# A graph network on one core: the list that steers TensorE's products is packed into one 32-bit word a product

## The chip, the cores and the metric

The kernel runs on one core of a Trainium2 chip. The metric is the device time of one execution, in microseconds (us). The engines of a core are TensorE (PE in the profile, with its weight loads as PEld), VectorE (DVE), ScalarE (ACT), GpSimd (POOL) and SyncE (SP); each takes its instructions from a sequencer of its own. In the profile an engine's name with a q (PEldq, ACTq) stands for what the sequencer does itself: register arithmetic, register loads, waits.

## The reference

Two stages on a graph of 50000 nodes and 25000 edges, with 64 features, in float32:

```python
h = relu(layernorm(x))
x = x + L0(h, edge_attr)      # msg = h[src] + edge_attr; mean of msg over dst; two linear layers with batch norm
h = relu(layernorm(x))
x = x + L1(h)                 # three layers, each:
#   out1 = mean over dst of (h @ lin1.T)[src];  out2 = mean over src of (h @ lin2.T)[dst]
#   h = relu(h @ root.T + b + out1 + out2)
# and the final product over the four h side by side
```

The segment means (a sum of edge messages by node, divided by the node's count) are what this change touches.

## The kernel before

Nodes are laid on 128 partitions times 400 tiles (a tile is one node on each partition), edges are sorted by tile into 196 chunks of 128. A chunk can hold edges of several tiles, so the sums are made by 595 pairs of chunk and tile: for each pair VectorE builds a 128x128 one-hot matrix (`Pairs.match`, L722, eight in one instruction) and TensorE multiplies it with the chunk's 64 columns of messages and adds the result to the tile's place in PSUM (`Pairs.add`, L742). Which chunk and which place belong to a pair depends on the data: the kernel computes a list on VectorE (`sorted_tables`, L499 to L511), and TensorE's sequencer loads eight pairs of it at a time (L731) into registers. Eight pairs are called a step here; there are 75 steps in one pass over the edges.

There are seven such passes: one in `first_edges` (the tiles are named `edges_...`, list `msg_first_list`), and two in each of three calls of `layer_steps` (tiles `layer_...`, list `kept_list`). One step of a pass in TensorE's queue is: the register load of 18 values, a wait for the step's one-hot matrices and two waits whose values stand in registers, and eight times a register instruction that turns two list values into addresses, followed by the matmul. A float32 matmul shows as two LDWEIGHTS and two MATMUL rows, so a step has 16.

Beside the steps TensorE has other work, in an order written out in the code:

- `first_edges`: in 49 of the 75 steps, ahead of the load, four rank products (`Rank.prefix`, L290 and L294), each of which waits for VectorE's answer to the one before.
- First pass of a layer: from step 25 (LAG) on, four products of 256 columns with the root weights (L901) follow the eight pairs.
- Second pass of a layer: from step 25 on four transposes (L912) follow the pairs, and from step 28 on also four products (L930; L924 with 128 columns in the last layer), whose results VectorE copies out (L980, L987). VectorE does that copy of the step before ahead of the one-hot matrices of this step: `keep_products(n - LAG - 4)` stands before `pr.match(dve, 1, n)`.

Of the kernel before, what the change touches and what calls it, by code (L numbers as in the profile page):

```python
# [16 lines left out]
I32 = mybir.dt.int32  # L17
U16 = mybir.dt.uint16
ALU = mybir.AluOpType
# [4 lines left out]
D = 64  # L24
N = 50000
E = 25000
C = 196
B = 4
CG = C // B
# [4 lines left out]
G = T // J  # L34
# [5 lines left out]
STEP = 8  # L40
STEPS = (PAIRS + STEP - 1) // STEP
WIDE = STEPS * STEP
# [4 lines left out]
BANKS = 4  # L47
# [11 lines left out]
class Chain:  # L59
# [5 lines left out]
    def add(self, ins):  # L65
        self.n += 1
        ins.then_inc(self.sem, 1)
        return self.n
# [349 lines left out]
def sorted_tables(nc, k, so, d, rows_of):  # L418
# [4 lines left out]
    with Scope(nc, "tables") as s:  # L423
# [26 lines left out]
        v = s.sem("v")  # L450
# [8 lines left out]
        with nc.Block() as block:  # L459
# [6 lines left out]
            def _(dve):  # L466
# [36 lines left out]
                ch.link(nc.vector.tensor_scalar(tile_i[:, :], tile_i[:, :], 1 + d * G, None, ALU.add))  # L503
                ch.link(nc.vector.tensor_scalar(fours_i[:, :], chunk_i[:, :], 2, None, ALU.logical_shift_right))
                ch.link(nc.vector.tensor_scalar(fours_i[:, :], fours_i[:, :], 1 + d * CG, None, ALU.add))
                for to, width in ((k.list[:, d], D), (so.first_list, W_ROW))[0:2 - d]:
                    ch.link(nc.vector.tensor_scalar(starts_i[:, :], chunk_i[:, :], width, None, ALU.mult))
                    nc.vector.tensor_copy(to[:, :, 0:STEP], by_step(ring_i[:, :]))
                    nc.vector.tensor_copy(to[:, :, STEP:2 * STEP], by_step(starts_i[:, :]))
                    nc.vector.tensor_copy(to[:, :, 2 * STEP], by_step(fours_i[:, :])[:, :, STEP - 1])  # L510
                    ch.link(nc.vector.tensor_copy(to[:, :, 2 * STEP + 1], by_step(tile_i[:, :])[:, :, STEP - 1]))  # L511
# [181 lines left out]
class Pairs:  # L693
# [30 lines left out]

    def add(self, t, d, n, msg, list_of):

        hot = d * HOTS + n
        if n % (STEP // 8) == 0:
            i = n // (STEP // 8)
            why = "places, chunks and counts are clamped or bounded where the list is made"  # L730
            _, at = self.nc.values_load_multi_w_load_instructions(list_of[0:1, i, :], engines=[t.engine], min_val=0, max_val=msg.shape[1], skip_runtime_bounds_check_because=why)  # L731
            within = lambda v, low, high: self.nc.s_assert_within(v, low, high, skip_runtime_bounds_check_because=why)
            self.places = [within(v, 0, (8 * BANKS - 1) * D) for v in at[0:STEP]]
            self.chunks = [within(v, 0, msg.shape[1] - msg.shape[1] // C) for v in at[STEP:2 * STEP]]
            waits = [within(v, 1, 2 * max(CG, G)) for v in at[2 * STEP:]]
            t.wait_ge(self.arrived, waits[0])
            t.wait_ge(self.free, waits[1])
        t.wait_ge(self.hot, hot + 1)
        for q in range(8):
            if 8 * n + q < PAIRS:  # L740
                place, chunk = self.places[8 * n % STEP + q], self.chunks[8 * n % STEP + q]
                add = self.nc.tensor.matmul(self.ring[:, bass.ds(place, D)], self.oh[:, hot % 3, q, :], msg[:, bass.ds(chunk, D)], start=False, stop=True, skip_group_check=True)  # L742
                if q % 4 == 3 or 8 * n + q == PAIRS - 1:
                    add.then_inc(self.done, 1)
# [814 lines left out]
class Kept:  # L1559


    def __init__(self, s):
# [6 lines left out]
        self.list = s.sb("list", [1, 2, STEPS, 2 * STEP + 2], U16)  # L1569
# [27 lines left out]
def build(nc, a, out):  # L1597
    with Scope(nc, "kept") as s:
# [8 lines left out]
        with Scope(nc, "early") as e:  # L1607
# [8 lines left out]
            with Scope(nc, "msg") as m:  # L1616
                own = m.sb("own", [P, C, W_ROW])
                so.first_list = m.sb("first_list", [1, STEPS, 2 * STEP + 2], U16)
                sorted_tables(nc, k, so, 0, own)
                first_edges(nc, k, so, h_tab, own, mean_tab)  # L1620
# [28 lines left out]
```

## Time and profile before

| | us |
|---|---|
| median of 3 runs | 5122.12 (5119.95 to 5134.97) |
| the profiled execution, its own time | 5125.46 |
| its span in the trace | 5123.1 |
| PE busy | 3548.6 (69% of the span) |
| PEld busy | 2636.9 (51%) |
| DVE busy | 2450.5 (48%) |
| POOL busy | 1992.6 (39%) |
| ACT busy | 1174.9 (23%) |

Register instructions are not counted as busy, so a time in which TensorE's sequencer loads or computes registers shows as idle time of PE and PEld, with the releaser "issue" when nothing else that the profile knows ended the wait. The costliest groups are the pair products (L742, 1313.0 us in the layers and 273.2 us in the first pass) and GpSimd's gathers (L767, 1259.2 us). No engine is busy over 70%. MATMUL rows overlap (one begins while the one before still runs), so the pace of TensorE is read from the starts.

### The profile page before, as it was taken

What the parts mean: (1) busy time and instruction counts of PE and PEld (TensorE: products, weight loads), DVE (VectorE), ACT (ScalarE), POOL (GpSimd) and SP (SyncE); (2) the same over time, 40 slices, a digit from 0 to 9 for tenths busy, and PEclk for the clock granted to TensorE, in tenths of its full rate; (3) what the DMA queues carried; (4) which work ended last, traced back from release to release, by engine and by line L of the source; (5) the groups of instructions that cost most, each with busy time, mean ns of one, the idle gap of its engine ahead of it and who ended that gap; (6) DMA issues with size and microseconds to landing.
All of it is one profiled execution on the core that took longest, in us unless ns stands there. A gap on an engine that the chain in (4) does not pass through costs nothing. (4 is left out here: it accounts for less than half of the span.)

```text
span 5123.1 us, 56829 instructions
## 1 busy us (share of the span) xinstructions
PE 3548.6 (69%) x14649; PEld 2636.9 (51%) x14649; DVE 2450.5 (48%) x5075; ACT 1174.9 (23%) x3754; POOL 1992.6 (39%) x1771
## 2 busy tenths in 40 slices
PE   6613346666699978567767777677777777776777
PEld 1200034444444346466666665666666656666666
DVE  9929844333333678624542444255334432552344
ACT  0002101111121447322222221222222212222222
POOL 0007758820000037577573001766720037577000
PEclk9855555555555988757765777587657765775666
DMA  0004322210244569515541333165323432562243
GB/s 18 19 20 138 118 73 38 36 27 19 72 142 116 126 175 328 192 33 162 184 123 40 132 136 129 28 190 185 89 62 131 140 105 61 181 193 63 79 117 96
DMA packets 317979, 552.51 MB, mean 108 GB/s; under 512 B 89101, under 2 KB 89419, under 8 KB 317627
## 3 DMA queue, kind: packets, MB, share of 16 engines
q1 hardware_dynamic: 228155, 471.47, 28.0%
q0 software_dynamic: 78400, 52.30, 6.1%
q10 hardware_dynamic: 11200, 25.91, 1.9%
q8 instruction: 121, 1.98, 0.2%
q14 instruction: 103, 0.84, 0.1%
HBM read 267.89 MB, written 281.55 MB: 107 GB/s over the span
## 5 line engine op out<-in xcount | busy, mean ns | idle before, releaser
L742 PE MATMUL layer_ps_ring<-layer_msg,layer_oh 128*128 x7140 | 1313.0, 361 | 768.5 <-DVE layer_oh L722 399.2
L767 POOL DMA_INDIRECT layer_msg<-m_tab,kept_other x1176 | 1259.2, 1071 | 1364.4 <-POOLq L93 884.2
L742 PEld LDWEIGHTS layer_ps_ring<-layer_msg,layer_oh 128*128 128x128 f32 x7140 | 1248.8, 270 | 900.4 <-issue 896.0
L752 ACT ACTIVATE layer_mean<-layer_ps_ring,kept_inv 128x64 f32<-128x64 f32 x2400 | 525.1, 330 | 2282.1 <-PE layer_ps_ring L742 2273.7
L722 DVE TENSOR_TENSOR layer_oh<-kept_lanes,kept_match 128x1024 f32<-128x1024 f32 x450 | 547.4, 1219 | 656.7 <-PE layer_ps_ring L742 656.7
L337 POOL DMA_INDIRECT sorted<-early_pay,early_spot x196 | 204.8, 1045 | 856.6 <-POOLq L93 797.1
L742 PE MATMUL edges_ps_ring<-msg_own,edges_oh 128*128 x1190 | 273.2, 424 | 253.5 <-issue 205.9
L742 PEld LDWEIGHTS edges_ps_ring<-msg_own,edges_oh 128*128 128x128 f32 x1190 | 259.4, 330 | 277.7 <-issue 277.7
L767 POOL DMA_INDIRECT msg_own<-h_tab,early_other x196 | 323.4, 1650 | 105.9 <-issue 58.9
L337 POOL DMA_INDIRECT sorted<-attr_attr,early_spot x196 | 193.7, 988 | 431.0 <-POOLq L93 371.6
L980 DVE COPY layer_m<-layer_ps_w 128x512 f32<-128x512 f32 x200 | 137.9, 691 | 393.1 <-PE layer_ps_w L930 388.8
L930 PE MATMUL layer_ps_w<-kept_wt,layer_rows_t 128*128 128x256 f32 x800 | 301.1, 543 | 1.1 <-DVE layer_m L980 0.9
L303 DVE SCALAR_TENSOR_TENSOR edges_junk<-early_iota,early_tile,edges_ps_rank 128x400 f32<-128x400 f32 x196 | 123.3, 630 | 297.9 <-PE edges_ps_rank L290 295.1
L930 PEld LDWEIGHTS layer_ps_w<-kept_wt,layer_rows_t 128*128 128x128 f32 x800 | 214.0, 280 | 43.1 <-issue 2.8
L752 ACT ACTIVATE edges_mean<-edges_ps_ring,kept_inv 128x64 f32<-128x64 f32 x400 | 87.5, 330 | 642.8 <-PE edges_ps_ring L742 642.8
L901 PE MATMUL layer_ps_w<-kept_wt,layer_turned_in 128*128 128x256 f32 x600 | 231.9, 555 | 0.0
L957 DVE TENSOR_TENSOR layer_y<-layer_ps_w,layer_y 128x256 f32<-128x256 f32 x150 | 62.8, 419 | 324.0 <-PE layer_ps_w L901 324.0
L217 PE MATMUL ln_ps_count<-ln_oh_tile,ln_oh_lane 128*128 128x400 f16 x196 | 85.8, 514 | 143.5 <-DVE ln_oh_tile L212 143.4
L1228 PE MATMUL mix_ps_z<-mix_turn_sb,early_w 64*128 64x500 f32 x200 | 184.8, 1074 | 0.0
L901 PEld LDWEIGHTS layer_ps_w<-kept_wt,layer_turned_in 128*128 128x128 f32 x600 | 165.3, 289 | 31.7
L755 ACT COPY layer_ps_ring<-layer_zeros 128x512 f32<-128x512 f32 x300 | 176.8, 589 | 9.4
L901 PE MATMUL layer_ps_t<-kept_wt,layer_turned_in 128*128 128x256 f32 x600 | 176.7, 447 | 0.0
(248 smaller groups left out, 4247.8 us busy)
## 6 DMA issues: line engine op xcount, KB each, us to landing
layer_y<-y_tab SPq DMA_DIRECT2D x200, 256.0 KB, 3.9
m_tab<-layer_m SPq DMA_DIRECT2D x100, 512.0 KB, 3.9
layer_turned_in<-t_tab SPq DMA_DIRECT2D x150, 256.0 KB, 3.8
y_tab<-layer_y SPq DMA_DIRECT2D x150, 256.0 KB
z_tab<-layer_mean SPq DMA_DIRECT2D x150, 256.0 KB, 2.3
layer_z<-z_tab SPq DMA_DIRECT2D x150, 256.0 KB, 3.0
m_tab<-fin_m SPq DMA_DIRECT2D x50, 512.0 KB
t_tab<-layer_rows_t SPq DMA_DIRECT2D x100, 256.0 KB, 3.0
```

The source lines that it names most:

```text
L217: self.nc.tensor.matmul(self.ps[i % 2][:, 0:T], self.oh_lane[:, i, :], self.oh_tile[:, i, :], start=not past(g, 1) and i < 2, stop=isinsta ...
L303: self.nc.vector.scalar_tensor_tensor(out=self.junk[:, i, :], in0=self.so.iota[:, 0:T], scalar=self.so.tile[:, self.d, c], in1=self.ps[i % ...
L337: self.nc.gpsimd.indirect_dma_start(out=self.so.tables[self.d], out_offset=bass.IndirectOffsetOnAxis(ap=self.so.spot[:, c:c + 1], axis=0), ...
L722: self.nc.vector.tensor_tensor(self.oh[:, at % 3], self.k.lanes[:, :].unsqueeze(1).to_broadcast([P, 8, P]), self.k.match[:, d, 8 * n:8 * n ...
L742: add = self.nc.tensor.matmul(self.ring[:, bass.ds(place, D)], self.oh[:, hot % 3, q, :], msg[:, bass.ds(chunk, D)], start=False, stop=Tru ...
L752: last = self.nc.scalar.activation(to[:, j * D:(j + 1) * D], self.ring[:, bank + j * D:bank + (j + 1) * D], ACT.Copy, scale=self.k.inv[:, ...
L755: self.nc.scalar.copy(self.ring[:, bank:bank + 512], self.zeros[:, :]).then_inc(self.free, 1)
L767: self.nc.gpsimd.indirect_dma_start(out=to(q), out_offset=None, in_=table, in_offset=bass.IndirectOffsetOnAxis(ap=index(q), axis=0), **({" ...
L901: at = nc.tensor.matmul(two[g % 2][:, q * 4 * D:(q + 1) * 4 * D], turned_in[:, g % AHEAD, q * P:(q + 1) * P], k.root(layer), start=True, s ...
L930: at = nc.tensor.matmul(ps_w[:, q * 4 * D:(q + 1) * 4 * D], rows_t[:, g % 3, q * P:(q + 1) * P], k.lin(layer + 1), start=True, stop=True)
L980: nc.vector.tensor_copy(m[:, g % 3, h * 512:(h + 1) * 512], ps_w[:, h * 512:(h + 1) * 512]).then_inc(m_kept, 1)
L1228: nc.tensor.matmul(ps_z[h][:, 0:H * Q], k.w1[:, :], tn.sb[:, s % 2, h * H * Q:(h + 1) * H * Q], start=True, stop=True).then_inc(made, 1)
```

## The change

The list becomes one int32 a pair. Bits 6 to 10 hold the tile's place in the ring of PSUM banks (a multiple of 64), bits 11 and up the first column of the chunk, and in the last two words of a step the low six bits hold the two counts that the sequencer waits for. TensorE's sequencer loads eight words a step and takes them apart.

```diff
-                ch.link(nc.vector.tensor_scalar(tile_i[:, :], tile_i[:, :], 1 + d * G, None, ALU.add))
+                nc.vector.tensor_tensor(by_step(ring_i[:, :])[:, :, STEP - 2], by_step(ring_i[:, :])[:, :, STEP - 2], by_step(tile_i[:, :])[:, :, STEP - 1], ALU.bitwise_or)
                 ch.link(nc.vector.tensor_scalar(fours_i[:, :], chunk_i[:, :], 2, None, ALU.logical_shift_right))
-                ch.link(nc.vector.tensor_scalar(fours_i[:, :], fours_i[:, :], 1 + d * CG, None, ALU.add))
+                ch.link(nc.vector.tensor_tensor(by_step(ring_i[:, :])[:, :, STEP - 1], by_step(ring_i[:, :])[:, :, STEP - 1], by_step(fours_i[:, :])[:, :, STEP - 1], ALU.bitwise_or))
                 for to, width in ((k.list[:, d], D), (so.first_list, W_ROW))[0:2 - d]:
                     ch.link(nc.vector.tensor_scalar(starts_i[:, :], chunk_i[:, :], width, None, ALU.mult))
-                    nc.vector.tensor_copy(to[:, :, 0:STEP], by_step(ring_i[:, :]))
-                    nc.vector.tensor_copy(to[:, :, STEP:2 * STEP], by_step(starts_i[:, :]))
-                    nc.vector.tensor_copy(to[:, :, 2 * STEP], by_step(fours_i[:, :])[:, :, STEP - 1])
-                    ch.link(nc.vector.tensor_copy(to[:, :, 2 * STEP + 1], by_step(tile_i[:, :])[:, :, STEP - 1]))
+                    ch.link(nc.vector.tensor_scalar(starts_i[:, :], starts_i[:, :], 11, None, ALU.logical_shift_left))
+                    ch.link(nc.vector.tensor_tensor(to[:, :], starts_i[:, :], ring_i[:, :], ALU.bitwise_or))
...
+    def within(self, value, top):
+        return self.nc.s_assert_within(value, 0, top, skip_runtime_bounds_check_because="clamped where the list is made")
...
-            _, at = self.nc.values_load_multi_w_load_instructions(list_of[0:1, i, :], engines=[t.engine], min_val=0, max_val=msg.shape[1], skip_runtime_bounds_check_because=why)
-            within = lambda v, low, high: self.nc.s_assert_within(v, low, high, skip_runtime_bounds_check_because=why)
-            self.places = [within(v, 0, (8 * BANKS - 1) * D) for v in at[0:STEP]]
-            self.chunks = [within(v, 0, msg.shape[1] - msg.shape[1] // C) for v in at[STEP:2 * STEP]]
-            waits = [within(v, 1, 2 * max(CG, G)) for v in at[2 * STEP:]]
-            t.wait_ge(self.arrived, waits[0])
-            t.wait_ge(self.free, waits[1])
+            _, self.at = self.nc.values_load_multi_w_load_instructions(list_of[0:1, STEP * i:STEP * (i + 1)], engines=[t.engine], min_val=0, max_val=(1 << 25) - 1, skip_runtime_bounds_check_because=why)
+            t.wait_ge(self.arrived, (self.at[STEP - 1] & 63) + (1 + d * CG))
+            t.wait_ge(self.free, (self.at[STEP - 2] & 63) + (1 + d * G))
...
-                place, chunk = self.places[8 * n % STEP + q], self.chunks[8 * n % STEP + q]
+                packed = self.at[8 * n % STEP + q]
+                place = self.within(packed & ((8 * BANKS - 1) * D), (8 * BANKS - 1) * D)
+                chunk = self.within(packed >> 11, msg.shape[1] - msg.shape[1] // C)
...
-        self.list = s.sb("list", [1, 2, STEPS, 2 * STEP + 2], U16)
+        self.list = s.sb("list", [1, 2, WIDE], I32)
```

TensorE's queue in the first pass of a layer, before: a step begins with the load of its 18 values, and one register instruction (ISA) stands ahead of each matmul.

```order
L731 TENSOR_LOAD kept_list
L742 ISA
L742 MATMUL layer_ps_ring<-layer_msg,layer_oh 128x64
L742 ISA
L742 MATMUL layer_ps_ring<-layer_msg,layer_oh 128x64
L742 ISA
L742 MATMUL layer_ps_ring<-layer_msg,layer_oh 128x64
```

The same place now:

```order
L731 TENSOR_LOAD kept_list
L732 REGISTER_ALU x2
L733 REGISTER_ALU x2
L740 ISA
L740 REGISTER_ALU
L740 ISA
L740 MATMUL layer_ps_ring<-layer_msg,layer_oh 128x64
L740 ISA
L740 REGISTER_ALU
L740 ISA
L740 MATMUL layer_ps_ring<-layer_msg,layer_oh 128x64
```

A step has four register instructions more ahead of its first pair, and each pair has three instead of one. The ISA rows are fused register instructions. The one before has four operations (multiply, add, multiply, add). Of the two now the first has three (a divide by 2048, into which the shift by 11 is built, multiply, add), the second two (multiply, add); the REGISTER_ALU between them is the AND. Nothing else moves on this queue, and the waits stand ahead of the same matmul as before.

VectorE's queue where the list is made in the second call, for `kept_list`, before:

```order
L500 TENSOR_SCALAR tables_tile_i<-tables_tile_i 1x600
L501 TENSOR_SCALAR tables_ring_i<-tables_ring_i 1x600
L503 TENSOR_SCALAR tables_tile_i<-tables_tile_i 1x600
L504 TENSOR_SCALAR tables_fours_i<-tables_chunk_i 1x600
L505 TENSOR_SCALAR tables_fours_i<-tables_fours_i 1x600
L507 TENSOR_SCALAR tables_starts_i<-tables_chunk_i 1x600
L508 CAST kept_list<-tables_ring_i 1x75x8
L509 CAST kept_list<-tables_starts_i 1x75x8
L510 CAST kept_list<-tables_fours_i 1x75
L511 CAST kept_list<-tables_tile_i 1x75
```

And now:

```order
L499 TENSOR_SCALAR tables_tile_i<-tables_tile_i 1x600
L500 TENSOR_SCALAR tables_ring_i<-tables_ring_i 1x600
L502 TENSOR_TENSOR tables_ring_i<-tables_ring_i,tables_tile_i 1x75
L503 TENSOR_SCALAR tables_fours_i<-tables_chunk_i 1x600
L504 TENSOR_TENSOR tables_ring_i<-tables_ring_i,tables_fours_i 1x75
L506 TENSOR_SCALAR tables_starts_i<-tables_chunk_i 1x600
L507 TENSOR_SCALAR tables_starts_i<-tables_starts_i 1x600
L508 TENSOR_TENSOR kept_list<-tables_starts_i,tables_ring_i 1x600
```

Two instructions on 600 values and four casts are gone, two short ORs, a shift and an OR on 600 values are new.

## Rows read from the trace of the kernel before

**Rows 1.** The page: the span.
```profile
span 5123.1 us, 56829 instructions
```

**Rows 2.** Line L731, whole span: count, duration ns min/median/max, first and last start.
```profile
L731 PEldq TENSOR_LOAD <-kept_list x450: 4250/4272/6034, 2171.5 to 5103.3; - x150
L731 PEldq TENSOR_LOAD <-msg_first_list x75: 4250/4267/4750, 692.1 to 1364.5; - x75
```

**Rows 3.** Line L748, ScalarE's load of one value and its three comparing operations.
```profile
L748 ACTq TENSOR_LOAD <-kept_full x350: 272/279/884, 683.2 to 5098.6; - x175
L748 ACTq FUSED_REGOPS  x350: 147/147/178, 683.7 to 5098.9; - x175
```

**Rows 4.** Lines L742 and L216, register instructions of TensorE's sequencer.
```profile
L742 PEldq FUSED_REGOPS  x4165: 55/55/65, 696.8 to 5108.9; - x199
L216 PEldq ALU_OP  x240: 32/32/42, 31.8 to 602.0; - x120
L216 PEldq FUSED_REGOPS  x60: 46/46/51, 33.0 to 597.9; - x60
```

**Rows 5.** Lines L1220 and L55 in 1420.5 to 1421, neighbours in TensorE's queue.
```profile
L1220 PEldq ALU_OP  x1: 32/32/32, 1420.6 to 1420.6; - x1
...
L55 PEldq ALU_OP  x1: 36/36/36, 1420.7 to 1420.7; - x1
```

**Rows 6.** Line L742 in 2248 to 2249.2, and line L731 in 2243 to 2306.
```profile
L742 PEldq FUSED_REGOPS  x8: 55/55/55, 2248.1 to 2249.1; - x8
...
L731 PEldq TENSOR_LOAD <-kept_list x12: 4251/4254/4259, 2243.7 to 2304.9; - x12
```

**Rows 7.** Line L731 in 2350 to 2600, 2830 to 3140 and 4830 to 5080.
```profile
L731 PEldq TENSOR_LOAD <-kept_list x40: 4252/4884/5413, 2348.0 to 2594.6; - x40
...
L731 PEldq TENSOR_LOAD <-kept_list x40: 4265/5452/5812, 2828.6 to 3133.2; - x40
...
L731 PEldq TENSOR_LOAD <-kept_list x37: 4250/4254/4927, 4830.1 to 5075.8; - x37
```

**Rows 8.** One stretch: length, busy of PE, PEld, DVE, ACT, POOL; PEclk, DMA.
```profile
2830.00:3140.00 310.00, 234.46 (x1116) 199.64 (x1115) 148.55 (x200) 63.18 (x243) 0.00 (x0) 0.77 0.38 133
```

**Rows 9.** Timeline of PE in 966 to 984: start, length, work, idle before.
```profile
971.32 3.67 PE L742 MATMUL edges_ps_ring<-msg_own,edges_oh 128*128 x16 [4.05 <-issue]
977.21 3.67 PE L742 MATMUL edges_ps_ring<-msg_own,edges_oh 128*128 x16 [2.21 <-DVE edges_oh L722]
980.67 0.54 PE L290 MATMUL edges_ps_rank<-edges_rank_oh,early_below 128*128 128x400 f16 x1
...
983.53 0.51 PE L294 MATMUL edges_ps_rank<-edges_rank_oh,early_upto 128*128 128x400 f16 x1
```

**Rows 10.** Waits in 2830 to 3140.
```profile
PE layer_ps_ring L742 <- DVE layer_oh L722: 44.5, 29, 1.8
PE layer_ps_ring L742 <- issue: 31.1, 11, 3.1
```

**Rows 11.** Timeline of PE, two steps of the second pass.
```profile
2861.31 3.73 PE L930 MATMUL layer_ps_w<-kept_wt,layer_rows_t 128*128 128x256 f32 x8
2864.83 0.68 PE L912 MATMUL layer_ps_t<-kept_ident,layer_mean 128*128 128x128 f32 x4
2867.15 2.55 PE L742 MATMUL layer_ps_ring<-layer_msg,layer_oh 128*128 x16 [1.64 <-DVE layer_oh L722]
...
2898.69 1.99 PE L742 MATMUL layer_ps_ring<-layer_msg,layer_oh 128*128 x16 [1.68 <-DVE layer_oh L722]
2900.52 1.95 PE L930 MATMUL layer_ps_w<-kept_wt,layer_rows_t 128*128 128x256 f32 x8
2902.30 0.60 PE L912 MATMUL layer_ps_t<-kept_ident,layer_mean 128*128 128x128 f32 x4
2905.96 3.67 PE L742 MATMUL layer_ps_ring<-layer_msg,layer_oh 128*128 x16 [3.06 <-issue]
```

**Rows 12.** Line L508, VectorE writing one part of a list.
```profile
L508 DVE CAST kept_list<-tables_ring_i x2: 765/766/766, 666.5 to 2157.1; 1x600 uint16<-1x600 int32 x2
```

More of the change, by code:

```diff
@@ L17 @@
 I32 = mybir.dt.int32
-U16 = mybir.dt.uint16
 ALU = mybir.AluOpType
@@ L729, in add @@
             i = n // (STEP // 8)
-            why = "places, chunks and counts are clamped or bounded where the list is made"
-            _, at = self.nc.values_load_multi_w_load_instructions(list_of[0:1, i, :], engines=[t.engine], min_val=0, max_val=msg.shape[1], skip_runtime_bounds_check_because=why)
-            within = lambda v, low, high: self.nc.s_assert_within(v, low, high, skip_runtime_bounds_check_because=why)
-            self.places = [within(v, 0, (8 * BANKS - 1) * D) for v in at[0:STEP]]
-            self.chunks = [within(v, 0, msg.shape[1] - msg.shape[1] // C) for v in at[STEP:2 * STEP]]
-            waits = [within(v, 1, 2 * max(CG, G)) for v in at[2 * STEP:]]
-            t.wait_ge(self.arrived, waits[0])
-            t.wait_ge(self.free, waits[1])
+            why = "places and chunks are clamped where the list is made"
+            _, self.at = self.nc.values_load_multi_w_load_instructions(list_of[0:1, STEP * i:STEP * (i + 1)], engines=[t.engine], min_val=0, max_val=(1 << 25) - 1, skip_runtime_bounds_check_because=why)
+            t.wait_ge(self.arrived, (self.at[STEP - 1] & 63) + (1 + d * CG))
+            t.wait_ge(self.free, (self.at[STEP - 2] & 63) + (1 + d * G))
         t.wait_ge(self.hot, hot + 1)
@@ L1617, in build @@
                 own = m.sb("own", [P, C, W_ROW])
-                so.first_list = m.sb("first_list", [1, STEPS, 2 * STEP + 2], U16)
+                so.first_list = m.sb("first_list", [1, WIDE], I32)
                 sorted_tables(nc, k, so, 0, own)
```

## Prediction

> **What bounds the kernel now.** I read the page, then TensorE's sequencer, because no engine is busy for more than 70% and TensorE idles with the releaser "issue". The span is 5123.1 us [rows 1]. The reader is to see four things.
>
> First, the load of 18 list values blocks the sequencer for 4.25 us, 525 times (450 and 75) [rows 2]: 525 times 4.25 is 2231 us in which nothing can be issued; TensorE only works off what was issued before.
>
> Second, where a step has nothing but its eight pairs (the first 25 steps of each pass in a layer), the sequencer is the whole period. Twelve loads start between 2243.7 and 2304.9, so 61.2 / 11 = 5.56 us a step, of which 4.25 is the load and about 1.3 the rest [rows 6]. The eight register instructions of a step start between 2248.1 and 2249.1, so about 133 ns a pair: 55 for the instruction and 78 until the next, with the matmul in it [rows 6].
>
> Third, with more work in a step it differs by pass. In the first pass of a layer the period is (2594.6 - 2348.0) / 39 = 6.32 us; in the second pass (3133.2 - 2828.6) / 39 = 7.81; in the last pass of all (5075.8 - 4830.1) / 36 = 6.83 [rows 7].
>
> Fourth, in the second pass the load is mostly not what is waited for. Of 40 steps 29 wait for VectorE's one-hot matrices, at 1.3 to 1.8 us, and 11 for issue, at up to 3.1 us [rows 10]. That is a ring: pair products, L930, VectorE's copy of its result, then the one-hot matrices, then the next pair products. On it stand, in a step at TensorE's higher clock, 1.83 us from the first pair to L930, 1.78 to L912 and, where VectorE ends the wait, 2.32 from L912 to the next pair [rows 11]; 5.93 in all. At the lower clock it is 3.46 (16 passes of a pair product end to end, 3.67 long in rows 9 with a last one that overlaps) + 3.52 + 2.32 = 9.3 [rows 9, 11]. The granted clock of the stretch is 0.77 of full, a mix of the levels 1.2 and 2.4 GHz [rows 8].
>
> **The load.** One value takes ScalarE's sequencer 0.272 us [rows 3], 18 take TensorE's 4.250 [rows 2]. If the cost is by value, each further one is (4.250 - 0.272) / 17 = 0.234 us, and eight take 0.272 + 7 x 0.234 = 1.91 us: 2.34 less a step. If it went by 32-bit words instead, nine words against eight, the saving would be at most 4.25 / 9 = 0.47 us. One word in rows 3 costs 0.272 and nine would then cost 4.25, which is 0.47 apiece; by value the two rows agree at 0.24 to 0.27. I take by value.
>
> The Trainium skill, "Runtime: NRT & Kernel Launch", section "Instruction fetch mechanics", says that such a load takes about 200 ns a register. The trace agrees in kind and has 236 a value; by the page's figure the saving would be 2.0 us instead of 2.34.
>
> **The unpacking.** Two register instructions next to each other, with no matmul between, start 0.1 us apart (1420.6 and 1420.7), 32 ns of which are the instruction itself [rows 5]: some 60 ns pass between two. That gap counts for each instruction that is added. A pair now has three register instructions: a fused one with the divide, the AND, and a fused one of multiply and add.
> - The last: 46 + 78 ns, the fused row of L216 and the gap with the matmul [rows 4, 6].
> - The AND: 32 ns if it costs what an add does [rows 4]. The three comparing and logical operations of ScalarE take 147 ns together [rows 3] against 46 for three plain ones on TensorE [rows 4], about 34 more apiece, so its upper bound is 66. I take the middle, 49, plus 60.
> - The one with the divide: 46 if it costs nothing extra, 147 by rows 3; a divide stands nowhere in the trace, so beyond 147 nothing bounds it. I take the middle, 97, plus 60.
> Together 124 + 109 + 157 = 390 ns a pair instead of 133: 257 more, 2.06 us for eight. The four instructions on the two counts are two ANDs and two adds, 2 x 109 + 2 x 92 = 0.40 us. The lower bound (46 and 32) is 322 ns a pair and 1.88 us a step in all, the upper one (147 and 66) 457 ns and 3.03 us.
>
> The same page and section of the Trainium skill speak of an issue floor of about 20 cycles an instruction, which would be 17 ns at the 1.2 GHz that "Advanced Engine Details and Errata", section "Clock Domains", gives the sequencer. By that the added instructions would cost some 0.3 us a step and the whole load saving would be kept. The trace disagrees: 0.1 us from one start to the next [rows 5].
>
> **The sum by place.** A step of the sequencer changes by -2.34 + 0.40 + 2.06 = +0.12 us, between -0.46 and +0.69.
> - Steps of pairs alone: 6 x 25 in the layers and 26 in the first pass, all bounded by the sequencer: 176 x 0.12 = +21 us.
> - First pass over the edges, the 49 steps with rank products. There the load stands bare (TensorE idles 4.05 us) and the pair products run at TensorE's own pace of 0.43 us a pair, slower than 0.39 of issue, with the rank chain behind them from 980.67 to 983.53 [rows 9]. So the added issue is hidden but for the first pair: -2.34 + 0.40 + 0.26 = -1.68, times 49 = -82 us. This is the safest gain.
> - First pass of the layers from step 25, 3 x 50 steps. Now 6.32 us, of which the sequencer alone explains 5.56 + 0.13 for one more wait; the rest is in loads longer than 4.25 (median 4.88) [rows 7]. I let that excess of 0.63 shrink with the values, to 0.28. New period 5.68 + 0.12 + 0.28 = 6.08, 0.24 less: -36 us.
> - Second pass of the first two layers from step 25, 2 x 50 steps. The shorter load removes the 11 of 40 issue waits, which cost about 3.0 - 1.7 = 1.3 us each, 0.36 a step. But in the ring a pair at the higher clock is now issued in 0.39 us where TensorE took 0.23: first pair to L930 is 8 x 0.39 = 3.12 instead of 1.83, and 0.26 comes on the way from the one-hot wait to the first matmul. The ring is 3.12 + 1.78 + 2.58 = 7.48 at the higher clock and 3.46 + 3.52 + 2.58 = 9.56 at the lower. Before, (9.3 - 7.45) / (9.3 - 5.93) = 0.55 of the steps were at the higher one (7.45 is 7.81 less 0.36). With that share it is 8.4; all at the higher clock, since long waits are gone, 7.48. I take the middle, 7.94, +0.13: +13 us, between -33 and +60.
> - Second pass of the last layer, 50 steps: the same ring with products of half the columns, so less of it is TensorE's: +0.25 a step, +12 us (my estimate from the case above; no row of its own).
> - The list: on VectorE four casts of up to 0.77 us [rows 12] go and cheaper instructions come, three times. At most -4 us, nothing if the gathered rows are waited for; I take -3.
> Sum: 21 - 82 - 36 + 13 + 12 - 3 = -75 us. The profiled execution took 5125.5, so 5050; its distance to the median of the runs, 5122.1, is 3. I say 5050.
>
> **Rivals.**
> - Cheap unpacking (the divide is a plain operation, extras of pair at the lower bound): each step 0.58 us below the above. 176 x -0.46 = -81; rank steps -85; first passes -0.8 each, -120; second passes about -0.45 and -0.3, -45 and -15. Sum -350: 4775; with the second passes no better than now, 4835. For it: adds cost only 9 ns inside a fused instruction (four operations 55, three 46 [rows 4]). Against: the comparing row. Chance 0.22, at about 4840.
> - The divide is slow, slower than before: it is made by a routine in the sequencer. Each further 100 ns on a pair are 0.8 us a step: 141 us in the bare steps, 120 in the first passes, about 90 in the second ones (the higher-clock steps and the last layer), little in the rank steps until 0.43 us a pair is passed: 350 us and more per 100 ns. It decides from a pair of about 411 ns on (75 us above the forecast at 3.5 us per ns). With the comparing cost for both (457 ns) it is 5285, with 100 ns more 5640. For it: nothing but the unknown price and the 147 of rows 3. Chance 0.27.
> - The load is paid by word or byte: only 0.47 saved, 1.87 us a step more than forecast in bare, rank and first-pass steps (375 steps, 700 us): about 5750. Against: rows 3 beside rows 2. Chance 0.05.
> - TensorE's clock: if with shorter pauses it stays at the higher level in the second passes, -46 against the forecast, if it falls, +47. That is inside the main case.
> The main case has 0.46.
>
> **How the numbers follow.** Main case 4950 to 5150. To hold 8 in 10 the range takes in most of cheap unpacking and the slow divide up to about 60 ns over the comparing price: 4820 to 5420. A change of 0.3% (15 us) is about what can be told from none. Faster is all of the cheap case, 0.34 of the main one: 0.56. Same 0.07 and slower 0.37, from the rest of the main case, the slow divide and the load by word.
>
> **What would show it.** L731 in the profile after: 1.9 us a load if it goes by value, 3.8 if by word. The first register instruction of a pair: 46, 97 or 147 ns or more. The starts of two loads in the bare steps: 5.7 us apart by forecast, 5.1 in the cheap case, over 6.2 in the slow one. The rank steps of the first pass must be 1.7 us shorter in every case but the last rival. In the second pass of a layer the first pair to L930 must be 3.1 us at the higher clock and no wait for issue be left; if it stays at 1.8, register instructions are issued beside each other more tightly than rows 5 show, and the forecast is too slow.

## The result, and the profile after

The changed kernel takes 4581.66 us (median of 4 runs, 4573.96 to 4584.02) against 5121.03 for the kernel before: a ratio of 0.894, 95% interval 0.892 to 0.8959. The forecast was 5050 us, and even the lower end of its range was 4820. The profiled execution is 551 us shorter by its span, 4571.9 against the 5123.1 of [rows 1].

The page of the changed kernel, its span, TensorE's busy time and the granted clock in 40 slices:

```profile
span 4571.9 us, 67253 instructions
...
PE 3634.6 (79%) x14649; PEld 2703.8 (59%) x14649; DVE 2447.9 (54%) x5069; ACT 1173.3 (26%) x3754; POOL 1998.3 (44%) x1771
...
PEclk9865555555555988858966666599566675985655
```

There are 10,424 more instructions than before, and still the time falls. Next the loads of the whole span (count, duration in ns as min/median/max, first and last start), which answer to [rows 2]:

```profile
L731 PEldq TENSOR_LOAD <-kept_list x450: 587/594/1485, 1980.0 to 4551.8; - x150
L731 PEldq TENSOR_LOAD <-msg_first_list x75: 587/592/881, 690.4 to 1173.7; - x75
```

This is the surprise. Eight values were forecast at 1.91 us; they take 0.59. The register instructions of one step of the second pass (line L740, 2601 to 2605.2) are cheaper than the forecast's middle, but dearer than its lower bound:

```profile
L740 PEldq FUSED_REGOPS  x16: 42/58/73, 2601.2 to 2604.0; - x16
...
L740 PEldq ALU_OP  x8: 32/32/36, 2601.3 to 2603.8; - x8
```

Two fused instructions (73 ns and 42 ns, the extremes of the first row) and an AND of 32 ns make 147 ns; 59, 61 and 78 ns lie between and behind them, so a pair is issued every 345 ns. Eight pairs span 2604.0 - 2601.2 = 2.8 us.

Where did the time go? The loads of L731 mark the steps, 40 of them in the first pass of the first layer (2113 to 2288) and 40 in its second pass (2439 to 2804), the stretches that answer to the first two lines of [rows 7]:

```profile
L731 PEldq TENSOR_LOAD <-kept_list x40: 592/804/1064, 2113.1 to 2283.7; - x40
...
L731 PEldq TENSOR_LOAD <-kept_list x40: 592/1195/1485, 2439.2 to 2796.1; - x40
```

The period of the first pass is (2283.7 - 2113.1) / 39 = 4.37 us, and was 6.32. That of the second is (2796.1 - 2439.2) / 39 = 9.15, and was 7.81. One half became much faster and the other slower. The windows of the two (length; busy PE, PEld, DVE, ACT, POOL; PEclk, DMA share, GB/s), of which the second answers to [rows 8], and the waits of TensorE for its pair products in the second, to be read beside [rows 10]:

```profile
2120.00:2300.00 180.00, 179.45 (x989) 154.53 (x988) 134.14 (x250) 65.37 (x252) 142.40 (x124) 1.00 0.81 263
2450.00:2830.00 380.00, 307.54 (x1164) 255.11 (x1163) 156.17 (x210) 65.35 (x252) 55.79 (x54) 0.68 0.35 117
...
PE layer_ps_ring L740 <- DVE layer_oh L719: 72.0, 42, 1.9
```

In the first pass TensorE shows as busy for 179.45 of 180 us at a clock of 1.00. That is not its own pace, as rows of MATMUL overlap and can stand wide apart in their starts without a gap:

```profile
2202.47 2.83 PE L740 MATMUL layer_ps_ring<-layer_msg,layer_oh 128*128 x16
2205.14 1.95 PE L899 MATMUL layer_ps_t<-kept_wt,layer_turned_in 128*128 128x256 f32 x8
2206.95 2.93 PE L740 MATMUL layer_ps_ring<-layer_msg,layer_oh 128*128 x16
```

From the first pair to L899 there are 2.67 us (1.73 at the higher clock where the pairs are issued faster, in an experiment below). The sequencer is what is full: between its loads at 2200.57 and 2205.02 its instructions follow one another, with 0.15 us as the widest gap. So the sequencer still bounds this pass. In the second pass TensorE waits once in every step for VectorE, 42 times, 1.7 us on average, at a clock of 0.68 where it was 0.77. The wait of the pair products for issue, 11 times 2.8 us before, is gone as forecast. The timeline of TensorE in that pass (start, length, work, idle before), beside [rows 11]:

```profile
2601.53 3.22 PE L740 MATMUL layer_ps_ring<-layer_msg,layer_oh 128*128 x16 [1.48 <-DVE layer_oh L719]
2604.54 3.35 PE L928 MATMUL layer_ps_w<-kept_wt,layer_rows_t 128*128 128x256 f32 x8
2607.73 0.60 PE L910 MATMUL layer_ps_t<-kept_ident,layer_mean 128*128 128x128 f32 x4
2610.22 3.54 PE L740 MATMUL layer_ps_ring<-layer_msg,layer_oh 128*128 x16 [1.90 <-DVE layer_oh L719]
2613.55 3.73 PE L928 MATMUL layer_ps_w<-kept_wt,layer_rows_t 128*128 128x256 f32 x8
2617.07 0.87 PE L910 MATMUL layer_ps_t<-kept_ident,layer_mean 128*128 128x128 f32 x4
```

From the first pair to L928 there are 3.01 and 3.33 us, where a step at the higher clock took 1.83; L928 stands at 3.35 to 3.73 us, about the length of the lower clock (3.73 in [rows 11]; 1.95 at the higher one). Over the edges, a load that stood bare cost TensorE 4.05 us [rows 9]; it is now 0.99:

```profile
970.06 3.15 PE L740 MATMUL edges_ps_ring<-msg_own,edges_oh 128*128 x16 [0.99 <-issue]
974.01 3.67 PE L740 MATMUL edges_ps_ring<-msg_own,edges_oh 128*128 x16 [0.80 <-ACT edges_ps_ring L753]
```

### The profile page after: what moved, and what is told of

It reads as the page before. It is cut to its first block and busy times, and to the rows that moved or that the text cites. A ratio compares the mean times of both kernels' runs of the same rounds, so it can differ in the third digit from the quotient of the medians.

```text
span 4571.9 us, 67253 instructions
## 1 busy us (share of the span) xinstructions
PE 3634.6 (79%) x14649; PEld 2703.8 (59%) x14649; DVE 2447.9 (54%) x5069; ACT 1173.3 (26%) x3754; POOL 1998.3 (44%) x1771
## 5 line engine op out<-in xcount | busy, mean ns | idle before, releaser
L740 PE MATMUL layer_ps_ring<-layer_msg,layer_oh 128*128 x7140 | 1465.3, 366 | 322.7 <-DVE layer_oh L719 250.4
L740 PEld LDWEIGHTS layer_ps_ring<-layer_msg,layer_oh 128*128 128x128 f32 x7140 | 1341.1, 267 | 483.2 <-issue 405.7
L928 PE MATMUL layer_ps_w<-kept_wt,layer_rows_t 128*128 128x256 f32 x800 | 346.8, 610 | 0.3 <-DVE layer_m L978 0.2
L740 PE MATMUL edges_ps_ring<-msg_own,edges_oh 128*128 x1190 | 266.2, 405 | 69.8 <-issue 44.6
L740 PEld LDWEIGHTS edges_ps_ring<-msg_own,edges_oh 128*128 128x128 f32 x1190 | 247.3, 307 | 97.8 <-issue 92.9
L928 PEld LDWEIGHTS layer_ps_w<-kept_wt,layer_rows_t 128*128 128x128 f32 x800 | 245.6, 322 | 52.6 <-issue 1.6
L216 PE MATMUL ln_ps_count<-ln_oh_tile,ln_oh_lane 128*128 128x400 f16 x196 | 85.7, 515 | 143.4 <-DVE ln_oh_tile L211 143.4
L985 DVE TENSOR_TENSOR layer_m<-layer_ps_w,layer_y 128x512 f32<-128x512 f32 x50 | 34.6, 691 | 226.8 <-PE layer_ps_w L922 226.8
L899 PE MATMUL layer_ps_w<-kept_wt,layer_turned_in 128*128 128x256 f32 x600 | 149.9, 394 | 0.0
L899 PE MATMUL layer_ps_t<-kept_wt,layer_turned_in 128*128 128x256 f32 x600 | 146.0, 386 | 0.0
L216 PEld LDWEIGHTS ln_ps_count<-ln_oh_tile,ln_oh_lane 128*128 128x128 f16 x196 | 20.4, 104 | 208.4 <-DVE ln_oh_tile L211 204.6
```

The source lines that it names most:

```text
L216: self.nc.tensor.matmul(self.ps[i % 2][:, 0:T], self.oh_lane[:, i, :], self.oh_tile[:, i, :], start=not past(g, 1) and i < 2, stop=isinsta ...
L899: at = nc.tensor.matmul(two[g % 2][:, q * 4 * D:(q + 1) * 4 * D], turned_in[:, g % AHEAD, q * P:(q + 1) * P], k.root(layer), start=True, s ...
L928: at = nc.tensor.matmul(ps_w[:, q * 4 * D:(q + 1) * 4 * D], rows_t[:, g % 3, q * P:(q + 1) * P], k.lin(layer + 1), start=True, stop=True)
```

## The experiments

Two questions were open. Why does a load of eight values take 0.59 us when 18 took 4.25? And is the second pass slower because of the ring over VectorE? "After" is the changed kernel in what follows; each kernel was run beside the kernel before, whose median was 5121.85 or 5126.87 us in these two sets of runs.

**The list in 32-bit values, nothing packed.** The kernel before with another type of list; the two counts are masked so that they stay bounded.

```diff
-            waits = [within(v, 1, 2 * max(CG, G)) for v in at[2 * STEP:]]
+            waits = [v & 127 for v in at[2 * STEP:]]
-        self.list = s.sb("list", [1, 2, STEPS, 2 * STEP + 2], U16)
+        self.list = s.sb("list", [1, 2, STEPS, 2 * STEP + 2], I32)
-                so.first_list = m.sb("first_list", [1, STEPS, 2 * STEP + 2], U16)
+                so.first_list = m.sb("first_list", [1, STEPS, 2 * STEP + 2], I32)
```

> The kernel before with one difference: its list of 18 values a step (places, chunks, counts apart, nothing packed) is kept as int32 instead of uint16, and the two counts pass an AND. Theory W (a register load is priced by the width of its values: uint16 about 0.234 us each, int32 about (0.59 - 0.27) / 7 = 0.045 us each): the load of 18 takes 0.27 + 17 x 0.045 = 1.0 us, the bare steps fall from 5.56 to about 3.5 us (GpSimd's gathers or TensorE then bound them), and the whole takes about 4350 us, less than the packed list's 4582, since nothing has to be unpacked. Theory N (a load is priced by the number of its values, cheap up to eight and dear beyond): the load stays at about 4.25 us and the whole at 5120 us. Theory B (by bytes): 72 bytes instead of 36, 8 us and more a load, over 7000 us.

Measured: 4840.92 us, ratio 0.945 (0.9427 to 0.9473), which no theory had. The loads of the whole span, and two neighbouring ones at 2084 and 2094:

```profile
L731 PEldq TENSOR_LOAD <-kept_list x450: 1585/3588/5827, 2084.0 to 4806.9; - x150
...
L731 PEldq TENSOR_LOAD <-kept_list x1: 1592/1592/1592, 2084.0 to 2084.0; - x1
...
L731 PEldq TENSOR_LOAD <-kept_list x1: 4277/4277/4277, 2094.8 to 2094.8; - x1
```

The same number of values of the same type costs 1.59 or 4.28 us, by turns from step to step. A row is 18 x 4 = 72 bytes, so if the list begins at a multiple of 16 bytes every second row does too, and the others lie 8 bytes beyond one. From this came the theory of the next runs, A: a load is a chain of accesses of some 0.25 us; one access brings four values if the list is of 32-bit values and begins at a multiple of 16 bytes, and one value otherwise.

**Loads of several sizes, first try.** 28 loads of 1 to 18 values at the start of the pass over the edges, nothing using them (the two tiles that are loaded from are not shown).

```diff
...
+                for tile in (pr.probe16, pr.probe32):
+                    for size in (1, 2, 4, 8, 12, 16, 18):
+                        for _ in range(2):
+                            nc.values_load_multi_w_load_instructions(tile[0:1, 0:size], engines=[t.engine], min_val=0, max_val=1, skip_runtime_bounds_check_because="zeros")
```

> The packed kernel with 28 register loads added once at the start of the first pass over the edges, on TensorE's sequencer: 1, 2, 4, 8, 12, 16 and 18 values, twice each, first from a uint16 tile, then from an int32 tile (their values are not used). Theory W: uint16 takes about 0.25, 0.5, 1.0, 1.9, 2.8, 3.8, 4.25 us, int32 about 0.27, 0.32, 0.41, 0.59, 0.77, 0.95, 1.04. Theory N: both types give the same curve, under 0.6 us up to 8 and far more from 12 or 16 on. Total within 60 us of the packed kernel.

Measured: nothing. Loads whose registers nothing reads are not in the trace; the time was that of after, 4581.55 us.

**Loads of several sizes, each used by a product.** 34 loads, each size twice in a row, and a product into a bank that is cleared anyway takes its place from the last value. All values are zero. In one run this kernel took 4640.64 us, the 34 loads (52 us by their rows) and products added to after.

```diff
...
+                for tile, cuts in ((pr.probe16, ((0, 1), (0, 2), (0, 4), (0, 8), (0, 16), (0, 18))),
+                                   (pr.probe32, ((0, 1), (0, 2), (0, 4), (0, 8), (0, 12), (0, 16), (0, 18), (1, 8), (2, 8), (4, 8), (2, 18)))):
+                    for start, size in cuts:
+                        for _ in range(2):
+                            _, got = nc.values_load_multi_w_load_instructions(tile[0:1, start:start + size], engines=[t.engine], min_val=0, max_val=1, skip_runtime_bounds_check_because="zeros")
+                            nc.tensor.matmul(pr.ring[:, bass.ds(got[size - 1], D)], k.ident[:, :], pr.zeros[:, 0:D], start=True, stop=True)
```

> The packed kernel with 34 register loads added once at the start of the first pass over the edges, each followed by a small product that uses its last value (all zeros, into a ring that is already zero). Each size twice. Theory A (a load is a chain of accesses of about 0.25 us; an int32 list that begins at a multiple of 16 bytes is read four values an access, everything else one value an access): uint16 with 1, 2, 4, 8, 16, 18 values 0.27, 0.5, 1.0, 1.9, 3.8, 4.25 us; int32 from an aligned start with 1, 2, 4, 8, 12, 16, 18 values 0.27, 0.5, 0.33, 0.59, 0.85, 1.1, 1.59; eight int32 values from value 1 or 2 on 1.9, from value 4 on 0.59; eighteen from value 2 on 4.28. Theory W (by width alone, alignment the chance of another cause): eight int32 values 0.59 from every start.

Measured, from narrow windows on the line of these loads. First 16-bit values: 8, and then 18 of them. Then 32-bit values from a multiple of 16 bytes: 12, 16 and 18 of them (a window can hold the last of one size and the first of the next). At the end 8 from the third value on, twice, and then the second of these with the first of 8 from the fifth value on (the 604):

```profile
L807 PEldq TENSOR_LOAD <-edges_probe x2: 1918/1922/1926, 686.7 to 688.8; - x2
...
L807 PEldq TENSOR_LOAD <-edges_probe x2: 4254/4260/4267, 698.9 to 703.4; - x2
...
L807 PEldq TENSOR_LOAD <-edges_probe x2: 843/846/850, 712.8 to 713.8; - x2
...
L807 PEldq TENSOR_LOAD <-edges_probe x1: 1101/1101/1101, 714.8 to 714.8; - x1
...
L807 PEldq TENSOR_LOAD <-edges_probe x2: 1606/1620/1635, 717.5 to 719.3; - x2
...
L807 PEldq TENSOR_LOAD <-edges_probe x2: 1935/1937/1939, 725.4 to 727.5; - x2
...
L807 PEldq TENSOR_LOAD <-edges_probe x2: 604/1270/1935, 727.5 to 729.7; - x2
```

| what is loaded | 1 | 2 | 4 | 8 | 12 | 16 | 18 |
|---|---|---|---|---|---|---|---|
| 16-bit, us | 0.29 | 0.52 | 0.99 | 1.93 | | 3.85 | 4.25 |
| 32-bit, from a multiple of 16 bytes, us | 0.31 | 0.54 | 0.33 | 0.59 | 0.85 | 1.11 | 1.63 |
| 32-bit, 4 or 8 bytes beyond one, us | | | | 1.97, 1.94 | | | 4.29 |

(The second of each two is given.) Four aligned values take 0.33 us, two take 0.54: the step of 0.26 us comes with each further four, and 18 are four fours and two ones, 1.11 + 2 x 0.26 = 1.63. Eight values that begin 16 bytes further take 0.60 again. Theory A holds in every cell, within 0.07 us. Every load of TensorE in the kernel before was of the first row, so its price by value was read rightly and carried to the wrong type.

**The packed list, 8 bytes later.** After, with the list begun at its third word, so that no load of eight is aligned. Nothing else is changed.

```diff
-                    ch.link(nc.vector.tensor_tensor(to[:, :], starts_i[:, :], ring_i[:, :], ALU.bitwise_or))
+                    ch.link(nc.vector.tensor_tensor(to[:, 2:2 + WIDE], starts_i[:, :], ring_i[:, :], ALU.bitwise_or))
...
-            _, self.at = self.nc.values_load_multi_w_load_instructions(list_of[0:1, STEP * i:STEP * (i + 1)], engines=[t.engine], min_val=0, max_val=(1 << 25) - 1, skip_runtime_bounds_check_because=why)
+            _, self.at = self.nc.values_load_multi_w_load_instructions(list_of[0:1, 2 + STEP * i:2 + STEP * (i + 1)], engines=[t.engine], min_val=0, max_val=(1 << 25) - 1, skip_runtime_bounds_check_because=why)
...
-        self.list = s.sb("list", [1, 2, WIDE], I32)
+        self.list = s.sb("list", [1, 2, 2 + WIDE + 2], I32)
...
-                so.first_list = m.sb("first_list", [1, WIDE], I32)
+                so.first_list = m.sb("first_list", [1, 2 + WIDE + 2], I32)
```

> The packed kernel with its list begun two values (8 bytes) later, nothing else. Theory A: each load of eight values is eight accesses, 1.9 us instead of 0.59; bare steps 4.1 to 5.4 us, first passes of the layers 4.36 to 5.4, rank steps +1.3, second passes unchanged because the ring with VectorE hides it; the sum is 176 x 1.3 + 150 x 1.0 + 49 x 1.3 = 440 us, about 5020. It is also what the forecast had priced: a load by value. Theory W or N (width or number of values alone): 0.59 us a load and 4582 us.

Measured: 5114.25 us, ratio 0.9978 (0.9959 to 0.9996), the loads at the price that the forecast had given them:

```profile
L731 PEldq TENSOR_LOAD <-kept_list x450: 1929/1942/2884, 2082.9 to 5093.9; - x150
```

This is the kernel that the forecast spoke of, with 1.93 to 1.94 us for 1.91. It lies 533 us above after, whose whole gain was 539: nearly all of the result hangs on where the list begins. Shifted by 8 bytes, the change is worth some 0.2%.

**The unpacked list, aligned.** The first experiment again with rows of 20 values, 80 bytes, so that every row begins at a multiple of 16 bytes (line numbers shift by one). Only the two counts of a step are masked; a pair has the one register instruction of before.

```diff
...
+                    ch.link(nc.vector.memset(to[:, :, 2 * STEP + 2:2 * STEP + 4], 0))
...
-        self.list = s.sb("list", [1, 2, STEPS, 2 * STEP + 2], I32)
+        self.list = s.sb("list", [1, 2, STEPS, 2 * STEP + 4], I32)
-                so.first_list = m.sb("first_list", [1, STEPS, 2 * STEP + 2], I32)
+                so.first_list = m.sb("first_list", [1, STEPS, 2 * STEP + 4], I32)
...
-            waits = [v & 127 for v in at[2 * STEP:]]
+            waits = [v & 127 for v in at[2 * STEP:2 * STEP + 2]]
```

> The unpacked list as int32 in rows of 20 values (18 and two zeros), so that every row begins at a multiple of 16 bytes and is loaded whole. Theory A: every load 5 accesses, about 1.33 us, none at 4.28. Bare steps about 3.6 us (4.1 packed), first passes of the layers about 4.0 (4.36 packed). In the second passes the ring with VectorE stays. Clock theory S (the low clock of the packed kernel there, 0.68, comes from pair products issued 0.34 us apart): it goes back to 0.77 and about 7.4 us a step, total about 4260. Clock theory P (it comes from the pauses for VectorE, 1.3 to 1.9 us in every step): about 9 us a step as in the packed kernel, total about 4480. Theory W: loads 1.6 us or more, no pattern by row.

Measured: 4302.22 us, ratio 0.8399 (0.8364 to 0.8434): 279 us less than after, without packing anything. Its loads (whole span, then 40 of the second pass), the window of that pass, and its timeline:

```profile
L732 PEldq TENSOR_LOAD <-kept_list x450: 1355/1362/3197, 1973.1 to 4289.4; - x150
...
L732 PEldq TENSOR_LOAD <-kept_list x40: 1365/1866/2936, 2410.3 to 2703.3; - x40
...
2410.00:2710.00 300.00, 237.52 (x1119) 202.15 (x1118) 148.19 (x201) 63.01 (x243) 107.53 (x106) 0.76 0.47 152
...
2573.01 1.99 PE L743 MATMUL layer_ps_ring<-layer_msg,layer_oh 128*128 x16 [1.68 <-DVE layer_oh L723]
2574.84 1.95 PE L931 MATMUL layer_ps_w<-kept_wt,layer_rows_t 128*128 128x256 f32 x8
2576.62 0.60 PE L913 MATMUL layer_ps_t<-kept_ident,layer_mean 128*128 128x128 f32 x4
2578.90 2.52 PE L743 MATMUL layer_ps_ring<-layer_msg,layer_oh 128*128 x16 [1.68 <-DVE layer_oh L723]
```

Loads are 0.77 us longer than in after, and yet a step of the second pass takes (2703.3 - 2410.3) / 39 = 7.51 us instead of 9.15. What is left as the cause is the unpacking: here the first pair to L931 is 1.83 us in a step at the higher clock, and the granted clock is 0.76 against 0.68. The wait for VectorE, 1.68 us, is about as long in both, so of the two theories of the clock the one that went by the pauses alone is refuted here.

The first pass of the layers is faster too, 4.03 us a step from step 25 on where after takes 4.36. Two steps of it in a row:

```profile
2119.84 1.90 PE L743 MATMUL layer_ps_ring<-layer_msg,layer_oh 128*128 x16
2121.57 1.95 PE L902 MATMUL layer_ps_t<-kept_wt,layer_turned_in 128*128 128x256 f32 x8
2123.35 1.89 PE L743 MATMUL layer_ps_ring<-layer_msg,layer_oh 128*128 x16
```

TensorE's own work of such a step is 2123.35 - 2119.84 = 3.51 us at the higher clock. In after it took 4.36, although it showed as busy: the rest was issue.

**One-hot matrices before the copies, in the kernel before.** VectorE's order in the second pass is exchanged, so that the one-hot matrices of step n no longer stand behind the copy of L930's result.

```diff
-                    if LAG + 4 <= n:
-                        add_product(n - LAG - 4) if last else keep_products(n - LAG - 4)
                     if n < HOTS:
                         pr.match(dve, 1, n)
+                    if LAG + 4 <= n:
+                        add_product(n - LAG - 4) if last else keep_products(n - LAG - 4)
```

> The kernel before with one difference on VectorE: in the second pass of each layer the one-hot matrices of step n are made ahead of the copy of the last products, not behind it. Ring theory (29 of 40 waits of the second pass are for the one-hot matrices because the copy stands before them): these waits go, the load of 4.25 us and TensorE's work remain: 7.8 us a step falls to about 6.5 to 7, and the whole by 3 x 50 x about 1 = 100 to 150 us, to about 4990. Rival (the pause ends with the load anyway, the one-hot wait only hides it): no change, within 20 us of 5121.

Measured: 5117.71 us, ratio 0.999 (0.9978 to 1.0002), no change. The waits of 2808 to 3117, to be read beside [rows 10]:

```profile
PE layer_ps_ring L742 <- issue: 69.8, 16, 5.1
PE layer_ps_ring L742 <- DVE layer_oh L722: 13.4, 4, 3.5
```

The wait changed its name, 83 us where there had been 76, and the time stayed, as the rival said: behind the wait for VectorE stood that for the sequencer, of about the same length in sum. It now falls on every second step, 20 times, 4.2 us on average. The loads of this stretch are to be read beside the second line of [rows 7]:

```profile
L731 PEldq TENSOR_LOAD <-kept_list x40: 4250/4965/7221, 2809.0 to 3110.5; - x40
```

They alternate: one takes 4.25 to 4.41 us, the next 5.5 to 7.2.

**The same exchange in after.** The edit is the one above.

> The packed kernel with the same exchange on VectorE. Ring theory: in the second pass after the change all 42 of 42 waits are for the one-hot matrices, at 9.1 us a step in the first two layers and 7.8 in the last; without the ring TensorE has no pause left, its granted clock goes from 0.68 to near 1 and a step takes about 5.5 us (4.6 in the last layer): 100 x 3.6 + 50 x 3 = 500 us less, about 4080. Rival (the low clock comes from the pair products being issued 0.34 us apart, not from the pauses): the pauses go but the clock stays near 0.6, about 8 us a step, and about 4450.

Measured: 4033.02 us (4028.61 to 4042.08), ratio 0.7873 (0.785 to 0.7896): 549 us less than after. The 40 loads of 2439 to 2632, the window, the waits in 2450 to 2640 and a step:

```profile
L731 PEldq TENSOR_LOAD <-kept_list x40: 587/1002/1686, 2439.7 to 2627.3; - x40
...
2439.00:2632.00 193.00, 191.85 (x1133) 166.85 (x1133) 150.11 (x202) 63.03 (x243) 68.74 (x66) 0.98 0.69 230
...
PE layer_ps_ring L740 <- issue: 0.3, 1, 0.3
...
2573.16 2.22 PE L740 MATMUL layer_ps_ring<-layer_msg,layer_oh 128*128 x16
2575.22 1.95 PE L928 MATMUL layer_ps_w<-kept_wt,layer_rows_t 128*128 128x256 f32 x8
2577.00 0.60 PE L910 MATMUL layer_ps_t<-kept_ident,layer_mean 128*128 128x128 f32 x4
2577.44 2.76 PE L740 MATMUL layer_ps_ring<-layer_msg,layer_oh 128*128 x16
```

A step goes from 9.15 to (2627.3 - 2439.7) / 39 = 4.81 us. The ring is broken, TensorE is busy 191.85 of 193 us and the granted clock rises from 0.68 to 0.98. Of the 4.34 us the removed wait is 1.7; nearly as much comes from L928 alone, which takes 1.95 us where it took 3.35 to 3.73. So the ring is what held the second pass of after. The eight pairs still reach from 2.22 to 2.76 us, so their issue is felt. And since they are issued no faster than in after, this refutes the other theory of the clock, that the slow issue alone lowers it: the slow issue and a wait in every step stood together where the clock was 0.68.

**Both together: aligned rows of 20, one-hot matrices first.**

> The last one and the exchange on VectorE (one-hot matrices ahead of the copy). Both gains are independent if the sequencer was the limit beside the ring: second passes about 4.3 us a step (VectorE's own work, 4.0 to 4.3 us, bounds them), first passes about 4.0, bare steps 3.6; against the packed list with the same exchange (4033) 150 x 0.5 + 150 x 0.35 + 100 x 0.4 less, about 3870. Rival: VectorE or GpSimd bound both already, within 30 us of 4033.

Measured: 3885.37 us (3882.05 to 3896.29), ratio 0.7592 (0.7558 to 0.7626). It beats before and after, and the packed list with the same exchange by 148 us. Its window in the second pass:

```profile
2402.00:2574.00 172.00, 164.53 (x1116) 147.98 (x1115) 147.87 (x199) 63.18 (x243) 118.56 (x108) 1.00 0.82 266
```

Of the two ways to a shorter load, the list in 32-bit values with aligned rows is the better one: it pays 0.77 us a step more for the load and saves 8 x 0.21 = 1.7 us of issue. Not all of that is seen in the time, 148 us in 525 steps.

## Why the prediction was wrong, step by step

The table gives the change of each part against before, from the first start to the last of L731 in each pass, in us. The middle column is the packed list begun 8 bytes later, whose loads cost what the forecast said.

| part | forecast | loads at 1.93 us | after |
|---|---|---|---|
| pass over the edges | -79 | -90 | -189 |
| first passes, steps 0 to 24 (three) | +9 | -5 | -97 |
| first passes, the rest | -36 | -69 | -293 |
| second passes, steps 0 to 24 (three) | +9 | -6 | -107 |
| second passes, the rest, layers one and two | +13 | +118 | +106 |
| the same, last layer | +12 | +44 | +38 |
| outside the passes | -3 | -3 | -9 |
| span | -75 | -10 | -551 |

- **The load: the step that failed.** "I take by value": 0.272 + 7 x 0.234 = 1.91 us. It is 0.59, so 2.34 us saved a step should have been 3.66. The 0.234 us a value was right for 16-bit values and for unaligned ones; no row of before showed another kind. By the two right-hand columns the 1.34 us between 1.93 and 0.59 are worth 541 us of span. The edit changed the type and the alignment of the list, and the forecast asked only how many values there were; its rival, by word or byte, did take the width in, but as something that makes a load dearer, and so pointed the wrong way.
  The Trainium skill, "Runtime: NRT & Kernel Launch", section "Instruction fetch mechanics", has about 200 ns a register "even for bulk". Here that holds in kind for 16-bit and unaligned lists (1.93 / 8 = 0.24 us), and not for aligned 32-bit ones: 0.59 / 8 = 0.074 us. The measurement decides.
- **The unpacking: right, somewhat dear.** Forecast 390 ns a pair, lower bound 322, measured 345. The divide takes 73 ns, not the middle of 97; the AND 32, not 49; the last one 42, not 46. The gaps of 60 and 78 ns, read from [rows 5] and [rows 6], came out at 59, 61 and 78. The slow divide, given 0.27, did not occur; the four instructions on the counts take 0.385 us against 0.40. The issue floor of about 20 cycles that the Trainium skill gives in the same section, weighed in the forecast, is no price for these instructions: an AND starts 91 ns before the next one (32 + 59), and three with a matmul take 345 ns.
- **The pass over the edges.** -79 forecast, -90 where the load cost what was said: the safest term, as the forecast called it. In after it takes all of the shorter load too: another 1.34 us in 75 steps would be 100, and 99 came.
- **The first passes.** With the load at 1.93 us the steps from 25 on take 5.88 us on average (forecast 6.08); the faster issue of eight pairs alone would give 0.36 of difference. With the true load they take 4.36, and the bound is the one that was forecast, the sequencer: the forecast's own chain with 0.59 and 345 ns in it gives 6.08 - 1.32 - 0.36 = 4.40.
- **The second passes: the ring right, the size wrong.** The pair products wait no more for issue, and the way from L912 (now L910) to the next pair is 2610.22 - 2607.73 = 2.49 us where 2.58 was forecast. The 3.12 us from the first pair to L930 (now L928) can't be tested as the forecast wanted: it spoke of a step at the higher clock, and none of the 38 whole steps is one. They show 2.92 to 3.54, 3.22 on average, and 3.46 is what TensorE takes at the lower clock by itself. What failed is the share of steps at the higher clock. The forecast took 7.94, between half of them and all, "since long waits are gone"; the granted clock fell instead from 0.77 to 0.68, and the period is 9.15, near the 9.56 of the lower clock alone. In sum +106 us for two passes, outside the given +60. The forecast had looked at the pauses and not at TensorE's work being spread thinner by its own issue: with faster issue and the same wait the clock is 0.76, with the same issue and no wait 0.98.
- The two errors have opposite signs. Had the load cost 1.91 us, the time would have been about 5114 us and not 5050, inside the range, but with a gain of 10 us in place of 75: second passes from step 25 on priced too low by 137 us would have stood against other parts priced too high by 73.

What stays open: how much of the 9.15 us is the longer way from the first pair to L928 and how much the lower clock. The timelines of after and of the aligned unpacked list narrow it down, by the means of 38 steps each. L928 to L910, where nothing is unpacked, takes 3.39 against 2.98 us, so 0.41 is the clock alone; the way to the next pair takes 2.54 against 2.30, about the unpacking of one pair; the first pair to L928 takes 3.22 against 2.27, and these 0.95 us can be either. Unpacking the values of a step before its waits would tell them apart, and was not tried. The clock itself was not set by any experiment. Also open in part is why the kernel before with the exchange stayed at 7.7 us a step (of 2808 to 3117), when its sequencer in the first pass managed 6.3. Its loads took 5.32 us on average there and 4.78 in the first pass of before, which is 0.5 of the 1.4 us; why every second load takes so long no run shows.

## What to carry to other kernels

Before pricing a load of registers from memory, ask for its type and its alignment as well as its length: make index lists 32 bits wide and start each piece at a multiple of 16 bytes before spending instructions on packing. When one of two waits of about the same length is removed, look at the other: exchanging VectorE's order was worth nothing in the kernel before (ratio 0.999) and 549 us once the load was short. And when work is issued more slowly than TensorE can do it, and each step has a wait besides, price the TensorE work behind it at the lower clock too; without the wait the clock stayed up here (0.98 and 1.00). Do not take an engine that shows as busy for the limit either: where its rows overlap, compare their starts with a kernel that issues faster.

## What the runs showed of the hardware

- A load of 32-bit values into TensorE's registers from a multiple of 16 bytes costs about 0.26 us for each four values (0.33, 0.59, 0.85, 1.11 us for 4, 8, 12, 16), a value left over costs the same 0.26, and 16-bit or unaligned values cost 0.24 each. Two aligned values (0.54 us) are thus dearer than four (0.33).
- Register instructions of TensorE's sequencer: AND 32 ns, multiply and add in one 42, the one with the divide 73, and 59 to 61 ns passed between the end of one and the start of the next, 78 with a matmul between (in single places more).
- The granted clock of the second pass was 0.68 with TensorE busy 307.54 of 380 us, 0.77 and 0.76 in kernels with 7.8 and 7.5 us a step, and 0.98 and 1.00 in the two kernels with the short loads and the exchange, where no pair product waits for VectorE. The first pass of after, with pairs issued 345 ns apart and no such wait, had 1.00.
